# Self-attention on eight cores: another order on the shared PSUM bank, finishing work in single steps, and a later load of layer 1's weights

### What does this kernel compute?

```python
def L0_attn(x, Wq, bq, Wk, bk, Wv, bv, Wo, bo, sinks):
    q = (x @ Wq.T + bq)   # 64 heads of 64
    k = (x @ Wk.T + bk)   # 8 heads, each for 8 query heads
    v = (x @ Wv.T + bv)
    scores = where(causal and within 128, q @ k.T * HD**-0.5, -1e30)
    probs = softmax(concat([scores, sinks]))[..., :-1]
    return (probs @ v) @ Wo.T + bo

x = layernorm(x + L0_attn(x, ...))
x = layernorm(x + L0_xattn(x, ctx, ...))   # two attentions, each with an MLP
x = layernorm(x + L0_ffn(x, ...))          # 8 experts, top 2
x = layernorm(x + L1_attn(x, ...)); x = layernorm(x + L1_xattn(x, ctx, ...)); x = layernorm(x + L1_ffn(x, ...))
```

### Which lines change?

In every step that has other work on the shared bank, TensorE and VectorE now take it first, and the query projection last, behind the output projection. The finishing is cut into smaller pieces, placed in steps 0, 1, 3, 7, 9, 11, 12, 13 and 15, which have no other work; its last pieces run two blocks later. The statistics of a norm and their aggregation are split by other work of VectorE. The own positions move from step 12 to 14. At the start of MLP c only the experts' weights are issued; those of layer 1 are issued at the start of cross attention d.

```diff
     def issue_next(self, sp):
-        for weights in self.next_weights:
-            weights.issue(sp)
-        self.next_weights = []
+        if self.next_weights:
+            self.next_weights.pop(0).issue(sp)
...
-        Y_COPY, Y_BACK, X_STEP, OWN_STEP = 4, 5, 2, 12
+        Y_COPY, Y_BACK, X_STEP, OWN_STEP = 4, 5, 2, 14
         K_STEPS, V_STEPS = {4: 0, 6: 1}, {8: 0, 10: 1}
-        FINISH = {6: [1], 7: [2], 8: [3], 9: [4], 11: [5], 13: [6]}
+        CONTEXT, INPUT, MIDDLE, LAST = range(4)
+        FINISH_DVE = {0: [("nx", 2)], 1: [("stats", 1, CONTEXT)], 3: [("con", 1)], 7: [("stats", 1, INPUT)], 9: [("x1", 1)],
+                      11: [("stats", 1, MIDDLE)], 12: [("n1", 1)], 15: [("stats", 1, LAST)]}
+        FINISH_POOL = {0: [("nxg", 2)], 1: [("keys_b", 2), ("rstd", 1, CONTEXT)], 3: [("con_g", 1)], 5: [("keys_d", 1)], 7: [("rstd", 1, INPUT)],
+                       11: [("rstd", 1, MIDDLE)], 12: [("n1g", 1)], 13: [("xc", 1)], 15: [("rstd", 1, LAST)]}
...
# VectorE
+                    stages = finish_of(FINISH_DVE, u)
+                    for stage in stages:
+                        finish(*stage)
+                    if other_work(u):
+                        other_copy(other_work(u))
+                    elif next_q(u):
                         q_copy(*next_q(u))
                     if 0 <= u - V_LAG < N:
                         late_rest(u - V_LAG)
+                    for stage, of, which in stages:
+                        if stage == "stats":
+                            norm.dve_moments(dve, of, *which)
...
+                    if other_work(u) and next_q(u):
+                        q_copy(*next_q(u))
...
# TensorE
-                    if next_q(u):
+                    what = other_work(u)
+                    if what:
+                        {"x": transpose_x, "k": project_k, "v": project_v, "y": transpose_y, "own": take_own}[what[0]](*what[1:])
+                    elif next_q(u):
                         project_q(*next_q(u))
                     if 0 <= (u - 5) // 2 < PAIRS:
                         project_o((u - 5) // 2, (0, 1) if u % 2 else (2, 3))
...
+                    if what and next_q(u):
+                        project_q(*next_q(u))
...
# cross attention
         with nc.Block() as block:
-            if cfg.awaited:
-                @block.sync
-                def _(sp):
+            @block.sync
+            def _(sp):
+                g.issue_next(sp)
+                if cfg.awaited:
                     cfg.awaited.wait(sp)
```

More of the change, by code:

```diff
@@ L127, in __init__, with dve_stats @@
         self.eps_added, self.rstd_ready = g.sem(name + "_eps_added"), g.sem(name + "_rstd_ready")
-    def dve_moments(self, dve, blk, n, src, width):
-        done = blk * self.per + n + 1
+    def dve_stats(self, dve, n, src, width):
         for k in range(self.seqs):
@@ L133, in dve_moments @@
         ins.then_inc(self.stats_done, 1)
-        dve.wait_ge(self.stats_done, done)
+    def dve_moments(self, dve, blk, n):
+        dve.wait_ge(self.stats_done, blk * self.per + n + 1)
         for k in range(self.seqs):
@@ L246, in self_attention, with finish_of @@
         nxg_ready, keys_b_ready, con_g_ready, keys_d_ready = (sem(n) for n in ("nxg_ready", "keys_b_ready", "con_g_ready", "keys_d_ready"))
-        Y_COPY, Y_BACK, X_STEP, OWN_STEP = 4, 5, 2, 12
+        Y_COPY, Y_BACK, X_STEP, OWN_STEP = 4, 5, 2, 14
         K_STEPS, V_STEPS = {4: 0, 6: 1}, {8: 0, 10: 1}
-        FINISH = {6: [1], 7: [2], 8: [3], 9: [4], 11: [5], 13: [6]}
+        CONTEXT, INPUT, MIDDLE, LAST = range(4)
[3 more added lines that the diff above has]
+                       11: [("rstd", 1, MIDDLE)], 12: [("n1g", 1)], 13: [("xc", 1)], 15: [("rstd", 1, LAST)]}
+        def finish_of(stages, u):
+            blk, i = divmod(u, STEPS)
+            return [(stage[0], blk - stage[1], stage[2:]) for stage in stages.get(i, ()) if 0 <= blk - stage[1] < NBLK]
         def next_q(u):
@@ L257, in next_q, with other_work @@
             return (pair, n) if pair < PAIRS else None
+        def other_work(u):
+            blk, i = divmod(u, STEPS)
+            if i == Y_BACK and blk:
+                return "y", blk - 1
+            if i == OWN_STEP and blk:
+                return "own", blk - 1
+            if blk + 1 < NBLK:
+                if i == X_STEP:
+                    return "x", blk + 1
+                if i in K_STEPS:
+                    return "k", blk + 1, K_STEPS[i]
+                if i in V_STEPS:
+                    return "v", blk + 1, V_STEPS[i]
+            return None
         turn_of = {}
@@ L266, in book_all @@
             for u in range(N + STEPS):
-                blk, i = divmod(u, STEPS)
+                if other_work(u):
+                    uses.append(other_work(u))
                 if next_q(u):
                     uses.append(("q",) + next_q(u))
[L270 to L280, removed]
             for n, what in enumerate(uses):
@@ L421, in _, with finish @@
                 pool.memset(ones[:, :], 1.0).then_inc(ones_ready, 1)
-                def finish(blk, stage):
+                def finish(stage, blk, which):
                     b = blk * PER
                     W = g.W
[L427 to L432, removed]
+                    if stage == "rstd":
+                        norm.pool_rstd(pool, blk, *which)
+                    if stage == "n1g":
                         pool.wait_ge(n1_ready, blk + 1)
@@ L435, in finish @@
                         pool.tensor_tensor(by_tile(n1g[:, :]), by_tile(n1[:, :]), every_tile(ln_g[:, :], PER), ALU.mult).then_inc(n1g_ready, 1)
+                    if stage == "xc":
                         pool.wait_ge(n1g_ready, blk + 1)
@@ L438, in finish @@
                         pool.tensor_tensor(by_tile(xc[:, :]), by_tile(n1g[:, :]), every_tile(ln_b[:, :], PER), ALU.add).then_inc(xc_ready, 1)
-                    if stage == 5:
-                        norm.pool_rstd(pool, blk, 3)
+                    if stage == "con_g":
                         pool.wait_ge(con_ready, blk + 1)
@@ L444, in finish @@
                                            every_tile(W["d_gy"][:, :], PER), ALU.mult).then_inc(con_g_ready, 1)
+                    if stage == "keys_d":
                         pool.wait_ge(con_g_ready, blk + 1)
@@ L449, in finish @@
                         ins.then_inc(keys_d_ready, 1)
-                    if stage == 6:
+                    if stage == "nxg":
                         pool.wait_ge(nx_ready, blk + 1)
@@ L453, in finish @@
                         pool.tensor_tensor(by_tile(nxg[:, :]), by_tile(nx[:, :]), every_tile(W["b_gy"][:, :], PER), ALU.mult).then_inc(nxg_ready, 1)
+                    if stage == "keys_b":
                         pool.wait_ge(nxg_ready, blk + 1)
@@ L472, in early_split @@
                     pool.tensor_tensor(early_tile(1, u), early_raw(u), early_tile(0, u).bitcast(F32), ALU.subtract).then_inc(early_ready, 1)
-                for u in range(N + STEPS):
-                    blk, i = divmod(u, STEPS)
+                for u in range(N + STEPS + 2):
                     if u == STEPS:
@@ L483, in _ @@
                         early_split(u - V_LAG)
-                    if blk:
-                        for stage in FINISH.get(i, ()):
-                            finish(blk - 1, stage)
+                    for stage in finish_of(FINISH_POOL, u):
+                        finish(*stage)
                 pool.wait_ge(keys_b_ready, NBLK)
@@ L655, in own_add, with y_back @@
                     ins.then_inc(work_free, 1)
[L657 to L666, removed]
-                            dve.wait_ge(g.context_loaded, 16)
[L668 to L673, removed]
+                def y_back(blk):
+                    what = ("y", blk)
+                    wait_made(dve, what)
+                    dve.tensor_tensor(res[:, :], p_w[:, 0:PER * DM], x_block(blk), ALU.add).then_inc(work_free, 1)
@@ new lines, in other_copy, with finish @@
+                def other_copy(what):
+                    to = {"x": xT_rest, "k": k_copy, "v": v_copy, "y": y_back, "own": own_add}[what[0]]
+                    to(*what[1:])
+                NORM_OF = {CONTEXT: lambda blk: (cols(g.context, blk, PER * DC), DC), INPUT: lambda blk: (res, DM),
+                           MIDDLE: lambda blk: (x_block(blk), DM), LAST: lambda blk: (xc, DM)}
+                def finish(stage, blk, which):
+                    if stage == "stats":
+                        n, = which
+                        if n == CONTEXT and blk == 0:
+                            dve.wait_ge(g.context_loaded, 16)
+                        if n == INPUT:
+                            wait_freed(dve, ("y", blk))
+                        if n == MIDDLE:
+                            dve.wait_ge(x1_ready, blk + 1)
+                        if n == LAST:
+                            dve.wait_ge(xc_ready, blk + 1)
+                        norm.dve_stats(dve, n, *NORM_OF[n](blk))
+                    if stage == "x1":
```

(20 more changed lines are left out.)

### Where does the old version spend its time?

The page is one execution under the profiler, slowest core; times in us unless marked ns, Lnnn a source line. Parts: engine busy times, 40 slices in busy tenths (PEclk is TensorE's granted clock), DMA queues, the critical chain, the costliest instruction groups (busy, mean ns, idle before and its releaser), DMA issues. The chain is left out here.

```text
span 1678.5 us, 59961 instructions; the slowest of 8 cores (1664.6 to 1678.5 us)
## 1 busy us (share of the span) xinstructions
PE 1463.9 (87%) x23220; PEld 1148.3 (68%) x23220; DVE 1100.8 (66%) x2616; ACT 1092.2 (65%) x5234; POOL 932.9 (56%) x1399
## 2 busy tenths in 40 slices
PE   5789999999999999999999999997496498897693
PEld 4577777777777777777777777775273275787472
DVE  4667787787777878778787787886352242435455
ACT  3787877878778787787878778785172152333362
POOL 1457676776767767676776767777232032332130
PEclk7999999999999999999999999999697677898896
DMA  6000000000000000000000000000304400000000
GB/s 175 6 6 6 11 9 6 11 6 11 10 5 11 6 9 11 6 11 6 10 11 6 11 6 10 8 6 4 88 1 138 130 1 1 1 1 1 1 2 6
DMA packets 31817, 32.06 MB, mean 19 GB/s; under 512 B 6512, under 2 KB 26928, under 8 KB 31024
## 3 DMA queue, kind: packets, MB, share of 16 engines
q1 hardware_dynamic: 31536, 28.23, 6.1%
HBM read 23.76 MB, written 0.26 MB: 14 GB/s over the span
## 5 line engine op out<-in xcount | busy, mean ns | idle before, releaser
L511 ACT ACTIVATE room<-a_s,a_shift 128x129 f32<-128x129 f32 (+1 forms) x2048 | 678.0, 363 | 27.2 <-DVE a_shift L619 27.2
L462 POOL TENSOR_TENSOR room<-room,a_rden 128x516 f32<-128x516 f32 (+1 forms) x512 | 416.2, 834 | 330.2 <-DVE a_rden L625 330.2
L511 ACT ACTIVATION_READ_ACCUMULATOR room<-a_s,a_shift 128x1 f32 x2048 | 469.0, 229 | 0.0
L526 ACT ACTIVATE room<-a_pt 128x512 f32<-128x512 f32 (+1 forms) x257 | 153.1, 596 | 212.5 <-PE a_pt L846 210.6
L618 DVE TENSOR_REDUCE a_shift<-a_s 128x4 f32<-128x516 f32 x256 | 177.8, 695 | 109.4 <-PE a_s L813 107.3
L813 PE MATMUL a_s<-a_kT,a_qT 64*64 64x128 f32 (+1 forms) x8192 | 224.9, 249 | 0.0
L592 DVE TENSOR_TENSOR a_qT<-a_work,a_bq 128x512 f32<-128x512 f32 x254 | 173.6, 684 | 65.0 <-PE a_work L744 65.0
L472 POOL TENSOR_TENSOR a_oT_l<-room,a_oT_h 128x256 fp32r<-128x256 f32 x256 | 186.6, 729 | 20.5
L813 PEld LDWEIGHTS a_s<-a_kT,a_qT 64*64 64x64 f32 x8192 | 196.3, 135 | 0.0
L744 PE MATMUL a_work<-a_xT_h,a_wq_h 128*128 128x256 f32 x508 | 170.7, 336 | 5.5 <-DVE a_wq_l L554 3.1
L856 PE MATMUL a_po<-room,a_v 128*64 128x256 f32 x1024 | 167.0, 405 | 0.0
(11 more groups left out here) (456 smaller groups left out, 3122.7 us busy)
## 6 DMA issues: line engine op xcount, KB each, us to landing
a_early_v<-a_v SPq DMA_DIRECT2D x64, 64.0 KB, 2.1
a_x<-x SPq DMA_DIRECT2D x16, 128.0 KB, 2.4
w_f_w<-L_ffn_w1T SPq DMA_DIRECT2D x1, 2048.0 KB, 9.7
w_f_w<-L_ffn_w3T SPq DMA_DIRECT2D x1, 2048.0 KB, 16.1
w_g_keys<-L_attn_keys SPq DMA_DIRECT2D x1, 2048.0 KB, 9.9
nx_all<-L_attn_WqT SPq DMA_DIRECT2D x1, 1536.0 KB, 12.3
room<-L_xattn_a_li_w SPq DMA_DIRECT2D x5, 256.0 KB, 5.5
nx_all<-L_attn_WqT SPq DMA_DIRECT2D x2, 256.0 KB, 7.1
```

The lines of the kernel that those rows point to most:

```text
L462: ins = pool.tensor_tensor(tiles, tiles, rden[:, u % 2, seg:seg + 4].rearrange("p (h a) -> p h a", a=1).broadcast_to([128, 4, width]), ALU ...
L511: ins = act.activation(probs[:, u % P_RING, to:to + width], s[:, first:first + width], ACT.Exp, bias=shift[:, par, seg:seg + 1], accum_out ...
L526: act.activation(probsT[:, u % 2, 1, at], p_t[:, 1, at], ACT.Copy).then_inc(pt_copied[1], 1)
```

### How fast was the old version?

| | us |
|---|---|
| time, median of 3 runs | 1735.72 |
| lowest and highest | 1683.95, 1839.99 |
| profiled execution, its time | 1680.3 |
| its span, slowest core (core 1) | 1678.5 |
| fastest core of the same execution (core 7) | 1664.6 |

### What happened to the run time?

The kernel now needs 1.5% less time.

The changed kernel takes 0.985 of the kernel before (95% interval 0.9833 to 0.9866), about 25 us of some 1684. The medians of all runs, 1723.7 and 1710.8 us, can't be set side by side: in about half of the changed kernel's runs one die ran slower, and the ratio leaves such runs out, of either kernel. The profiled execution took 1658.9 us.

What follows compares the result with a forecast made beforehand. TensorE was taken to bound the self-attention. From 1684 us, 8 came off for self-attention (25 won, 18 lost, perhaps 1 more) and 8 for layer 1's later weights, giving 1668 us, range 1640 to 1700.

Steps and rivals of the forecast that it cites:

- TensorE bounds the self-attention and waits for VectorE's copy out of the shared bank: Steady self-attention blocks: TensorE idles some 37 us of 1010, 30.2 before key and value projections awaiting the query copy.
- Finishing moved: 25 us won: Self-attention steps 6 and 8: without finishing ahead of VectorE's copy, 0.7 + 0.95 us saved in each of 15 blocks.
- The turned order loses 18 us in step 2: Queries wait for transposed x, copied by ScalarE then VectorE: 1.4 us instead of 0.17, in each of 15 blocks.
- Elsewhere the turned order wins nothing, perhaps 1 us: Other self-attention steps: queries wait equally behind the other work; perhaps 1 us won from the short copy of own positions.
- The drain between the last scores and cross attention b: Between self-attention's last scores and cross attention b; the prediction gave it no term in its sum.
- The later load: Start of cross attention d: TensorE waits 27.5 us for its sequencer during both loads; issuing layer 1's later wins 8 us.

### Why the prediction held, and where its steps missed

The forecast was 1668 us (1640 to 1700), about 1% below before. The kernel took 0.985 of before, 1659 us on the 1684 of the sum; its two fastest executions took 1656.8 and 1658.9. **The main cause is waiting taken away in two places. The load of layer 1's weights, issued a stage later, gives 14 us (with both loads issued at MLP c again the kernel takes 0.9931 of before instead of 0.9849). The finishing of the block before, taken out from ahead of VectorE's copies in steps 6 and 8 of each block (keys and values), gives some 25 us, of which the turned order on the shared bank gives 11 back and the longer drain 3.**

- *TensorE bounds the self-attention and waits for VectorE's copy out of the shared bank.* Right. Every us taken from a step came off the block: with the transposed x alone put back behind the queries, a block went from 69.55 to 68.27 us and the kernel to 0.9717. Of the 30.2 us that the prediction puts down to the copy of the queries the rows name it for 29.2; it changes nothing in the sum.
- *Finishing moved: 25 us won.* Right in size. Steps 6 and 8 went from 5.68 and 5.97 to 5.01 and 5.00 us, 1.64 a block, 25 us in 15 blocks, and they stay short (5.01 and 4.95) with the queries put first in every step again. The reason needs a finer word: VectorE has 0.5 to 0.6 us free ahead of the copy, and only finishing beyond that cost time. Two statistics put back in step 6 without their aggregation cost 0.13 us; a statistic and a scaling put back in step 8 cost 0.70. So in step 6 it was mostly the split of statistics and aggregation that won, in step 8 the other place.
- *The turned order loses 18 us in step 2, where the bank passes through ScalarE and then VectorE.* Right: 1.45 us of wait in each, the step 1.27 us longer, 19 us in 15 blocks. With that one step back in the old order the kernel is 22 us faster than as changed.
- *Elsewhere the turned order wins nothing, perhaps 1 us.* Missed. Keys indeed merely pass their 0.17 us on to the queries, and values cost a little more (the queries wait 4.7 us behind them, where the values themselves waited 2.0 with the queries first). But the output turned back and the own positions no longer wait, nor do the queries behind them, and their steps are 0.25 and 0.40 us shorter; less 0.1 a block in the value steps that is 8 us in 15 blocks. I had priced only the own positions' copy, though that of the residual is short too: 0.42 us against 0.69 for a copy of queries. The copies explain the waits, about 0.17 us a step; the rest of the 0.25 and the 0.40 was not tested.
- *The drain between the last scores and cross attention b.* Put at nothing in the sum. It grew by 3.2 us on core 1 and by 3.1 in the mean of the eight cores. The last norm's scaling, now two blocks late, falls into it: VectorE scales for 1.57 us there, and the output projection's longest wait for GpSimd is 1.87 us where it was 0.41. That link is read from the trace, no run isolates it.
- *The later load: TensorE's 27.5 us ahead of cross attention d are instruction fetch slowed by the load traffic; about half of 16 us won.* The term came out at 14 to 16 us instead of 8, and its mechanism was wrong; that its sign was right is luck. SyncE must issue the phase's loads before the next phase begins. It ended its issues at 1319.6 us, 15.6 us after the arithmetic, and d began at 1320.4. With the same bytes issued in the other order, layer 1's small loads first, SyncE was done at 1291.3 us, and the wait was 13.0 us with 329 GB/s in flight. The trace of before had said so: in the table of waits, GpSimd's first instruction of d waits 17.6 us for SyncE's queue, while TensorE's row names only its own sequencer. I read the one row and not its neighbour, and I set TensorE's 27.5 us against a wait of ScalarE for TensorE (11.7 us), which is not the same wait.

So the gain of 25 us beside the forecast 16 is made up thus: 7 more from the turned order outside step 2, 6 to 7 more from the later load, 3 less for the drain, and 1 less for step 2. The misses partly cancel, and the range of 60 us was wide enough for what was left.

The Trainium skill ("DMA: Bandwidth & Descriptors", section "Issuing engines are not separate DMA queues") says that the time a sequencer takes to initiate a DMA "is usually small relative to the DMA itself". It is so for most of layer 1's loads in the trace of before, 0.43 to 0.5 us against 3.0 us and more to landing; in sum, 30 loads with the first held for 18.3 us, it set the start of a phase.

### What carries over to other kernels?

Where phases end for all engines together, as in this kernel, a load issued in a phase that does not use it is free only if its issuing ends before the phase does: count the issues, look for one that is held behind large loads, and put the loads where a long phase covers them (here cross attention d), or the many small ones ahead of the few large. When two users share a bank, order them by how long each takes to leave it: what passes through two engines goes last (22 us here), and what leaves by a short copy goes first (0.25 and 0.40 us a step here). An in-order engine takes extra work ahead of a copy that others wait for only as far as its free time there reaches; read that free time from the timeline before placing pieces.

### What did the runs show of the hardware that was not expected?

One DMA issue of 64 KB held SyncE for 18.31 us (17.79 in a second kernel; 15.7 to 19.6 over the eight cores of both) behind three loads of 2 MB; the same issue took 0.34 us in a phase with no large load just before it. On core 1 the hold ended 3.6 us after the second of the three loads had landed (3.2 in the second kernel), and before the third had. With layer 1's 30 loads first (one of them 2 MB, most of them small), the issue behind that one load of 2 MB took 0.43 us and the experts' three large ones 0.43, 0.43 and 1.66 us, so the holding depends on what is queued ahead of an issue, not on the total of bytes. Whether it is the number of large loads ahead or the third one's many pieces of 512 bytes is not separated by any run. On core 1 a phase followed the last issue by 0.8 to 1.0 us in all three kernels where SyncE was last.
